# Eight of 32 pixel gathers moved from GpSimd's indirect loads to TensorE and VectorE

### What does this kernel compute?

```python
def _level(x, idx, W, b, p, gp):            # level 0: p = 1, gp = 16
    t = x.reshape(Bsz, C, h, p, h, p).transpose(0, 2, 4, 3, 5, 1).reshape(Bsz, h * h, p * p * C)
    t = t[:, idx]                            # the gather
    t = t.reshape(Bsz, h * h // gp, gp * p * p * C)
    return t @ W.T + b
...
outs = [_level(x, idx, W, b, p, GP) for idx, W, b, p in Ws]
outs = [outs[0]] + [_interp_linear(o, n_tokens) for o in outs[1:]]
h = concatenate(outs, axis=-1) @ Wf.T + bf   # 4 x 256 tokens of 192
h = h + attention(layernorm(h))              # 12 heads of 64
h = h + experts(layernorm(h))                # 8 experts, top 2, and a shared one
```

### What does the change do?

Half 1's last eight places are no longer loaded by GpSimd, which issues 24 gathers in place of 32. The pixels are loaded whole (`x0_raw`, 128 groups of 32 pixels, one group on each partition) and split into a high and a low part. A pixel number is taken apart into a coarse part (its group of sixteen pixels, 256 of them, two to a partition) and a fine one (which of the sixteen). TensorE spreads the coarse parts over all partitions, VectorE compares them with the partition's groups (`heat`), TensorE picks whole groups of sixteen by these one-hot columns (`pick_0`, two places in a unit, four units), and VectorE masks fifteen of the sixteen pixels and sums (`pick_fine`). The units of `pick_0` stand where `keep_busy` stood, or between the transposes and level 0 of half 0; the fourteen matmuls of `keep_busy` ahead of half 1 become eight. ScalarE's two copies of the attention weights, back to back before, are set ahead of half 0's copy and behind it.

```diff
--- before.py
+++ after.py
@@ -189,7 +189,7 @@
         wr_in = sem("wr_in")
         w2s_in = sem("w2s_in")
         idx12_in, x12_in = sem("idx12_in"), sem("x12_in")
-        EARLY = 11
+        EARLY = 3
         g0_in = [sem("g0_in_half0"), sem("g0_in_half1_early"), sem("g0_in_half1_last")]
 
         first_raw_in = [sem("first_raw_in_0"), sem("first_raw_in_1")]
@@ -205,6 +205,13 @@
         trash_zeroed = sem("trash_zeroed")
         added = [sem("added_0"), sem("added_1")]
 
...
@@ -284,6 +291,23 @@
 
         onehot = we[:].rearrange("p a c n -> p (a c n)")
 
+        BY_MATMUL = GP // 2
+        BY_DMA = GP - BY_MATMUL
+        FINE = 16
+        XC = FINE * B * CH
+        UNIT_BANK = (2, 6, 7, 1)
+        early_ws = ws[:].rearrange("p a n -> p (a n)")
+        spread = early_ws[:, 0:BY_MATMUL * P]
+        hot = early_ws[:, 1024:1024 + 2 * BY_MATMUL * P].rearrange("p (c n) -> p c n", c=2)
+        x0_hi, x0_lo = early_ws[:, 3072:3072 + 2 * XC], early_ws[:, 3456:3456 + 2 * XC]
+        all_ones = early_ws[:, 4224:4224 + P]
+        early_w2s = w2s[:].rearrange("p m d -> p (m d)")
+        x0_raw, masked = early_w2s[:, 0:2 * XC], early_w2s[:, 384:384 + 2 * XC]
+        fine_mask = early_w2s[:, 768:768 + BY_MATMUL * FINE]
+        fine_no = early_w2s[:, 896:896 + FINE]
+        coarse, whole, fine = (early_w2s[:, 912 + i * BY_MATMUL:912 + (i + 1) * BY_MATMUL] for i in range(3))
+        coarse_int = early_w2s[:, 936:936 + BY_MATMUL].bitcast(I32)
+
 
         wq_raw = (w2e[:].rearrange("p a m d -> p (a m d)"), wq_rest[:])
 
@@ -323,6 +347,7 @@
             sp.dma_start(idx12[:], ins["idx12"].broadcast_to((P, N1 + N2))).then_inc(idx12_in, 16)
             sp.dma_start(patch_no[:], ins["patch_no"]).then_inc(idx12_in, 16)
             sp.dma_start(x12[:], ins["x12"]).then_inc(x12_in, 16)
+            sp.dma_start(x0_raw, ins["x0"].rearrange("(p j) c -> p (j c)", p=P)).then_inc(x0_in, 16)
             for dst, src in ((ident, "ident"), (w2t, "w2t"), (w1t, "w1t"), (w0t, "w0t"), (i1m, "i1m"), (i2m, "i2m"),
                              (bcat, "bcat"), (wft, "wft"), (tri, "tri"), (iota8, "iota8"), (token_no, "token_no"),
                              (trash_no, "trash_no")):
@@ -380,7 +405,7 @@
             nc.gpsimd.memset(empty[:], 0.0).then_inc(empty_ready, 1)
             pool.wait_ge(idx_in, 16)
             for half in range(2):
-                for g in range(GP):
+                for g in range(BY_DMA if half else GP):
                     c = half * GP + g
                     nc.gpsimd.indirect_dma_start(out=g0[:, half, g, :], out_offset=None, in_=ins["x0"],
                                                  in_offset=bass.IndirectOffsetOnAxis(ap=idx0[:, c:c + 1], axis=0)).then_inc(g0_in[half + (c >= GP + EARLY)], 16)
@@ -581,6 +606,21 @@
             t.then_inc(pe_tok, 1)
             pick_1(range(7, 8))
 
+            for i in range(2):
+                pe.wait_ge(rows_ready, i + 1)
+                mm(bank[:, 1 + 2 * i, :], all_ones, spread[:, i * 512:(i + 1) * 512], start=True, stop=True).then_inc(rows_spread, 1)
+
+            def pick_0(u):
+
+                pe.wait_ge(hot_ready, u // 2 + 1)
+                for i in range(2):
+                    g = 2 * u + i
+                    terms = [(c, part) for part in (x0_lo, x0_hi) for c in range(2)]
+                    for n, (c, part) in enumerate(terms):
+                        t = mm(bank[:, UNIT_BANK[u], i * XC:(i + 1) * XC], hot[:, c, g * P:(g + 1) * P], part[:, c * XC:(c + 1) * XC],
+                               start=(n == 0), stop=(n == 3))
+                t.then_inc(units_done, 1)
+
             pe.wait_ge(tok_copied, STEP["o2"])
             for half in range(2):
                 mm(bank[0:EMB, 6 + half, :], o2s[:], i2m[:, half], start=True, stop=True).then_inc(pe_tok, 1)
@@ -589,21 +629,23 @@
                 for j in range(4 * half, 4 * half + 4):
                     t = nc.tensor.transpose(bank[:, 0, j * B * C1:(j + 1) * B * C1], x1p[:, j * P:(j + 1) * P], ident[0:B * C1, 0:B * C1])
             t.then_inc(turned, 1)
-            pe.wait_ge(tok_copied, STEP["i2_1"])
-            keep_busy(2)
+            pe.wait_ge(x0_split, 2)
+            pick_0(0)
             pe.wait_ge(grouped, 2)
             for b in range(B):
                 t = nc.tensor.transpose(bank[0:96, 1, b * P:(b + 1) * P], s1g[:, b], ident[:])
             t.then_inc(pe_tok, 1)
 
-            keep_busy(2)
+            pe.wait_ge(tok_copied, STEP["i2_1"])
+            pick_0(1)
             pe.wait_ge(tok_copied, STEP["t1"])
+            pe.wait_ge(hot_ready, 2)
             for q in range(2):
                 for c in range(2):
                     t = mm(bank[:, 3, q * EMB:(q + 1) * EMB], x1t[:, c, 2 * q:2 * q + 2].rearrange("p b t -> p (b t)"), w1t[:, c],
                            start=(c == 0), stop=(c == 1))
             t.then_inc(pe_tok, 1)
-            keep_busy(1)
+            pick_0(2)
             pe.wait_ge(tok_copied, STEP["o1"])
             for half in range(2):
                 for q in range(2):
@@ -630,11 +672,13 @@
 
             pe.wait_ge(grouped_0, 1)
             turn_half(0, 0, B)
+            pick_0(3)
             level_0(0, 0, B, "t0_0")
             pe.wait_ge(tok_copied, STEP["a_0"])
             fuse(0, (0, 1))
             pe.wait_ge(g0_in[1], 16 * EARLY)
-            keep_busy(14)
+            pe.wait_ge(units_picked, 3)
+            keep_busy(8)
             pe.wait_ge(grouped_0, 2)
             turn_half(1, 0, 1)
             keep_busy(1)
@@ -1062,8 +1106,8 @@
             grouped_rows(s1g[:], bank[:, 0, 0:8 * B * C1], 8).then_inc(grouped, 1)
             copied("t1", lambda: fn(x1t[:].rearrange("p c b t -> p b c t"), bank[0:96, 1, :].rearrange("p (b c t) -> p b c t", b=B, c=2), ACT.Copy))
             copied("o1", lambda: fn(o1s[:].rearrange("p q e -> p (q e)"), bank[:, 3, 0:2 * EMB], ACT.Copy))
-            sc.wait_ge(wqkv_in, 16 * KC)
-            for c in range(KC):
+            def copy_wq(c):
+                sc.wait_ge(wqkv_in, 16 * KC)
                 fn(wq[:, c], wq_raw[c], ACT.Copy).then_inc(wq_hi_ready, 1)
 
             def copy_half(step, half, first, end):
@@ -1080,8 +1124,10 @@
                 fn(h[:].rearrange("p (b i) d -> p i b d", i=2)[:, half, b:b + images],
                    bank[:, bk, place * D:(place + images) * D].rearrange("p (b d) -> p b d", b=images), ACT.Copy).then_inc(h_in, 1)
 
+            copy_wq(0)
             copy_half("t0_0", 0, 0, B)
             copy_level_0("a_0", 0, 0, B)
+            copy_wq(1)
             copy_h(1, 0, 0, 2)
             copy_half("t0_1a", 1, 0, 1)
             copy_level_0("a_1a", 1, 0, 1)
@@ -1307,8 +1353,48 @@
                     tt(cols(wq[TAIL:P, 1]), cols(wq_raw[1][TAIL:P]), cols(wq[TAIL:P, 1].bitcast(F32)), ALU.subtract).then_inc(wq_split, 1)
 
 
+            def spread_places():
+
+                places = idx0[:, GP + BY_DMA:2 * GP]
+                vec.wait_ge(idx_in, 16)
+                nc.vector.memset(all_ones.bitcast(F32), 1.0)
+                ts(whole, places, 1.0, None, ALU.mult)
+                ts(fine_no[:, 0:EXPERTS], iota8[:, 0], 0.0, None, ALU.add)
+                ts(fine_no[:, EXPERTS:FINE], iota8[:, 0], float(EXPERTS), None, ALU.add)
+                step(ts(coarse_int, places, 4, None, ALU.arith_shift_right))
+                step(ts(coarse, coarse_int, 1.0, None, ALU.mult))
+                for g in range(BY_MATMUL):
+                    x = ts(spread[:, g * P:(g + 1) * P], ident[:], coarse[:, g:g + 1], None, ALU.mult)
+                    if g % 4 == 3:
+                        x.then_inc(rows_ready, 1)
+                step(stt(fine, coarse, -float(FINE), whole, ALU.mult, ALU.add))
+                tt(fine_mask.rearrange("p (g j) -> p g j", j=FINE), fine_no.unsqueeze(1).to_broadcast([P, BY_MATMUL, FINE]),
+                   fine.unsqueeze(2).to_broadcast([P, BY_MATMUL, FINE]), ALU.is_equal).then_inc(x0_split, 1)
+                vec.wait_ge(x0_in, 16)
+                step(nc.vector.tensor_copy(x0_hi, x0_raw))
+                tt(x0_lo, x0_raw, x0_hi.bitcast(F32), ALU.subtract).then_inc(x0_split, 1)
+
+            def heat(i):
+
+                vec.wait_ge(rows_spread, i + 1)
+                for c in range(2):
+                    x = ts(hot[:, c, i * 512:(i + 1) * 512], bank[:, 1 + 2 * i, :], patch_no[:, 8 + c:9 + c], None, ALU.is_equal)
+                x.then_inc(hot_ready, 1)
+
+            def pick_fine(u):
+                vec.wait_ge(x0_split, 2)
+                vec.wait_ge(units_done, u + 1)
+                if u:
+                    vec.wait_ge(units_picked, u)
+                step(tt(masked.rearrange("p (n c) -> p n c", c=B * CH), bank[:, UNIT_BANK[u], 0:2 * XC].rearrange("p (n c) -> p n c", c=B * CH),
+                        fine_mask[:, 2 * u * FINE:2 * (u + 1) * FINE].unsqueeze(2).to_broadcast([P, 2 * FINE, B * CH]), ALU.mult))
```

(21 more changed lines are left out.)

### What did one profiled run look like?

The page is one execution under the profiler, slowest core; times in us unless marked ns, Lnnn a source line. Parts: engine busy times, 40 slices in busy tenths (PEclk is TensorE's granted clock), DMA queues, the critical chain, the costliest instruction groups (busy, mean ns, idle before and its releaser), DMA issues.

```text
span 398.7 us, 7396 instructions
## 1 busy us (share of the span) xinstructions
PE 361.0 (91%) x2567; PEld 304.5 (76%) x2567; DVE 238.9 (60%) x691; ACT 172.9 (43%) x463; POOL 147.7 (37%) x130
## 2 busy tenths in 40 slices
PE   0996896989999999999889998999999999999994
PEld 0654575867877787788568776899999999999994
DVE  1700466998487568757857879923375566665520
ACT  1145135677668757866753451101332232232231
POOL 6777201234356124200003025620545446446224
PEclk9998899899999999999999999999999999999999
DMA  7980000000445300000000001256446376373122
GB/s 194 337 318 5 2 1 2 1 2 2 122 172 200 137 0 0 0 2 1 0 2 2 1 13 67 93 153 229 165 108 222 84 245 206 90 255 77 15 20 25
DMA packets 14828, 35.57 MB, mean 89 GB/s; under 512 B 3728, under 2 KB 10368, under 8 KB 13520
## 3 DMA queue, kind: packets, MB, share of 16 engines
q1 hardware_dynamic: 8656, 24.73, 18.5%
q0 software_dynamic: 6144, 10.48, 10.6%
HBM read 27.48 MB, written 7.75 MB: 88 GB/s over the span
## 4 chain that ended last, share of the span: by engine, by line
PE 64%; DVE 14%; POOL 9%; issue 6%; ACT 5%; DMA 1%; DVEq 0%; ACTq 0%; POOLq 0%
PE bank L520 8%; POOL g L385 8%; PE bank L524 5%; PE bank L523 5%; PE bank L521 5%; PE bank L522 5%; PE bank L720 5%; PE bank L1002 4%; PE bank L692 4%; PE bank L704 4%; PE bank L915 4%; PE bank L805 4%; DVE wins L1617 2%; DVE negmax L1388 1%; PE bank L973 1%
## 5 line engine op out<-in xcount | busy, mean ns | idle before, releaser
L1200 ACT ACTIVATE gate<-bank 128x320 f32<-128x320 f32 (+1 forms) x60 | 28.1, 470 | 69.4 <-PE bank L524 69.3
L485 POOL DMA_INDIRECT out_tokens<-ye,wn x24 | 39.1, 1631 | 34.8 <-ACT ye L1235 21.2
L1520 DVE TENSOR_TENSOR he<-gate,bank 128x320 f32<-128x320 f32 x48 | 23.4, 488 | 45.5 <-PE bank L524 45.5
L1119 ACT ACTIVATE prob<-bank,negmax 128x256 f32<-128x256 f32 x96 | 44.5, 472 | 7.2 <-DVE negmax L1388 7.2
L1388 DVE TENSOR_REDUCE negmax<-bank 128x2 f32<-128x512 f32 x48 | 32.9, 686 | 11.3 <-PE bank L692 11.1
L1002 PE MATMUL bank<-w2e,he 128*128 128x192 f32 x192 | 34.8, 333 | 1.0 <-DVE ye L1655 1.0
L385 POOL DMA_INDIRECT g<-in_x,idx_s x32 | 31.2, 975 | 10.4 <-issue 9.4
L1002 PEld LDWEIGHTS bank<-w2e,he 128*128 128x128 f32 x192 | 30.8, 190 | 3.6 <-issue 2.6
L704 PE MATMUL bank<-ident,prob 128*128 128x128 f32 x192 | 29.8, 278 | 3.1 <-ACT prob_t L1128 3.0
L495 POOL TENSOR_SCALAR we<-raw 128x3072 fp32r<-128x3072 f32 x6 | 16.5, 2752 | 43.5 <-PE bank L524 38.6
L1396 DVE TENSOR_SCALAR prob<-prob,rinv 128x256 f32<-128x256 f32 x96 | 30.7, 362 | 1.7
(11 more groups left out here) (236 smaller groups left out, 892.9 us busy)
## 6 DMA issues: line engine op xcount, KB each, us to landing
raw<-in_w SPq DMA_DIRECT2D x8, 1536.0 KB, 7.1
w2e<-in_w SPq DMA_DIRECT2D x6, 576.0 KB, 6.8
slots_in<-empty POOLq DMA_DIRECT2D x4, 645.0 KB, 3.6
xd<-slots_in SPq DMA_DIRECT2D x8, 258.0 KB, 6.8
raw<-in_w POOLq DMA_DIRECT2D x4, 384.0 KB, 3.5
w2e<-in_wqkv SPq DMA_DIRECT2D x1, 1152.0 KB, 7.6
wq_rest<-in_wqkv SPq DMA_DIRECT2D x1, 1152.0 KB, 9.9
w2e<-in_w POOLq DMA_DIRECT2D x2, 576.0 KB, 5.5
```

Source lines behind the costliest of these rows:

```text
L485: nc.gpsimd.indirect_dma_start(out=out, out_offset=bass.IndirectOffsetOnAxis(ap=wn[0:rows, par, s, 1:2].bitcast(I32), axis=0), in_=ye[0:ro ...
L1119: last = fn(prob[:, at, half], bank[:, at, half * TOK:(half + 1) * TOK], ACT.Exp, bias=negmax[:, at, half:half + 1], accum_out=rowsum[:, a ...
```

### What were the times without the change?

| what | value |
|---|---|
| device time, median of 3 runs (lowest to highest) | 400.47 us (399.74 to 401.24) |
| the profiled execution: its time; its span in the trace | 400.77 us; 398.7 us |
| busy share of the span: TensorE, VectorE, ScalarE, GpSimd | 91%, 60%, 43%, 37% |
| share of GpSimd's gathers (L385) in the chain that ended last, whole span | 8% |
| the same share in the chain of the first 75 us | 40.4% |

### Did it help?

Faster: a run takes 1.5% less time than it did.

The changed kernel takes 393.9 us (median of 4 runs, 393.88 to 394.28) against 400.11 us before (4 runs, 399.36 to 401.24): a ratio of 0.9845, 95% interval 0.9819 to 0.987, so 6.2 us less. The span of the profiled execution went from 398.7 to 391.9 us.

A forecast was written before the change was run, and what follows sets the result against it. GpSimd's gather row was taken to bound the kernel until attention; removing eight gathers saves 9.9 us, but TensorE then limits half 1's gain to 3.4 to 5.3 us, passed on to the end: 396.0 us, range 393.8 to 399.0.

The forecast's parts named there:

- Eight gathers are 9.9 us, and the last of 24 lands near 35 us: GpSimd's gather row before attention: removing eight gathers at 1.24 us saves 9.9 us; the last of 24 lands near 35 us.
- The worry that VectorE's new work slows the gathers to 36 or 37 us: GpSimd's gather row: the last gather might land at 36 to 37 us if VectorE's added work slows the issue.
- VectorE has room: VectorE before half 0's regroup: idle 10.49 us; four comparisons under 2.8 us, each unit's mask and sum somewhat over 1 us.
- The picks cost TensorE 4 to 5 us: TensorE before half 1: four units at 0.75 to 1.1 us each, plus the spreading, make about 4 to 5 us.
- TensorE then sets the start of half 1: Start of half 1: TensorE, no longer the gather row, sets it, giving a gain of 3.4 to 5.3 us of the 9.9.
- Half 0 is fused near 38 us as before, or later, then 2.0 to 3.0 us of unread matmuls, so half 1 begins at 40 to 42 us: TensorE up to half 1's first transpose: half 0 fused near 38 us, eight unread matmuls, transpose at 40 to 42, not 45.35.
- Everything behind shifts by the same amount: Layer norm, attention and experts after half 1: they wait for no load this would outrun, so shift by 3.4 to 5.3 us.

### Why was the prediction right, and which term was mis-sized?

The main cause is the earlier end of GpSimd's row of pixel loads, 24 indirect gathers in place of 32: the second half of the level-0 tokens (half 1) has its pixels and is regrouped at 34.9 us in place of 45.0. With the eight loads put back into the changed kernel, half 1 waiting for them behind fourteen unread matmuls (those of `keep_busy`, whose result nobody reads) as in the kernel before, and all else of the change kept, it took 401.1 us, a ratio of 1.0015 (0.999 to 1.004) to the kernel before; without them it takes 393.9, a ratio of 0.9845.

- *Eight gathers are 9.9 us, and the last of 24 lands near 35 us.* Right: half 1's regroup waited for the data until 34.86 us, 10.2 us earlier than before. The worry that VectorE's new work slows the gathers to 36 or 37 us did not come true: while it compared and masked, a gather took 0.94 to 0.95 us, as before, and while it prepared the places none took over 1.01. The Trainium skill's page "Perfetto Trace Analysis", section "DMA Instruction — SWDGE (GPSIMD)", says that such an instruction ends in the profile when the descriptors are made, not when the data are there; the trace agrees, as the last gather before took 0.94 us and its data were there 2.36 us after its start.
- *VectorE has room.* Right, though its work was more than forecast: the four comparisons took 2.73 us (forecast under 2.8) and a mask and its sum 1.4 us (forecast somewhat over 1), but preparing the places for the comparisons and splitting the pixels, from 17.0 to 20.6 us, stood in no term; all of it is 11 us. Half 0's regroup came 1 us later and nobody waited for it.
- *The picks cost TensorE 4 to 5 us.* Right: the four units and the spreading took 4.2 us in the chain (1.07, 0.88, 0.93, 0.88 and 0.46).
- *TensorE then sets the start of half 1.* Right: half 1's first transpose followed the unread matmuls without a wait, 2.8 us after the regroup was done. Those eight matmuls now stand in the chain themselves, with 1.8 us; whether fewer of them would still hold the clock no run shows. In the kernel before without the eight loads and with its fourteen unread matmuls, half 1 lay ready for 6.3 us, and only 397.2 us came out.
- *Half 0 is fused near 38 us as before, or later, then 2.0 to 3.0 us of unread matmuls, so half 1 begins at 40 to 42 us.* This term was mis-sized: half 0 was fused by 36.2 us, the unread matmuls took 2.0 us, the low end, and half 1 began at 37.9 us, a gain of 7.5 us where 3.4 to 5.3 were forecast. Two things were left out. ScalarE's copies of the attention weights, 2.1 us each, stood both ahead of half 0's copy; with one set behind, that copy started at 32.0 in place of 33.2 us (with the two back to back again in the changed kernel, at 32.9). And the forecast kept the slow pace of the fuses before (2.7 us for half 0's first two images), which was that of half the clock: before, TensorE paused for 2.01 and 0.78 us, and the granted clock then fell, to a mean of 0.59 from 35 to 40 us. With the pause closed, it stayed at 1.00 and the same fuses took 1.6 us. The Trainium skill's page "TensorE: Matmul & The Clock Gate", section "HAM oscillation — how this bites in real kernels", tells of a kernel in which a wait for loads between two bursts of matmuls drops the clock, so that the next burst starts slow. The rows agree in kind: without the eight loads and the picks, and with eight unread matmuls, the mean clock from 35 to 40 us was 0.66 with the pauses of 2.01 and 0.78 us, and 1.00 with the copies set apart and pauses of 0.68 and 0.78.
- *Everything behind shifts by the same amount.* Nearly: the shift was 7.46 us at the start of attention and 6.66 us at 79 us, where a stretch of low clock in attention lasted longer in the profiled execution; at the end of the span it was 6.8 us. So the forecast gain of 4.5 us met 6.2 measured, and the time of 393.9 us lay 0.1 us inside the range: half 1's start was forecast 2 to 4 us too late, and part of that was given back. That it still lay inside is luck: with the whole 7.46 us it would have been some 393 us, below the range.

How the parts act together: the copies' order alone on the kernel before gave 400.1 us against 400.2, no gain. The kernel before with the eight loads left out, nothing in their place and eight unread matmuls took 396.7 us (395.8 to 397.7) against 401.0; with the order added, 392.8. In the traces, half 1 began at 40.43 us in the one and at 36.90 in the other. An earlier half 0 counts only when the loads no longer decide.

### What carries over to other kernels?

When a row of loads is shortened, the next limit is what had hidden in its shade: read the other engines' rows up to that point, with what they would do if their order or clock were better, for their times before had slack that nobody had to mind. A pace read from a stretch of low clock is not that of the changed kernel if the change fills the pause that lowered it. And a reordering worth nothing by itself (400.1 us against 400.2) can be worth some 3 us (the next stage began at 36.90 in place of 40.43 us, 0.6 us of it an earlier start) beside the part that makes its stage the limit.

### What did the hardware show?

- A pause of 0.68 or 0.65 us and one of 0.78 us soon after left the clock at 1.00 (two kernels); pauses of 2.01 and 0.78 us in the same place were followed by a fall in each of the three kernels that had them.
- The stretch of low clock early in attention follows the same pause (1.96 us) with the same instructions in both kernels, and lasted longer after the change: in the last two of four stretches of 2 us the clock was 0.88 and 1.00 before, and 0.50 and 0.65 after. The lead over the kernel before was 0.8 us less behind it. In the changed kernel with the copies back to back, the clock was 1.00 throughout that part, after the same pause, and 0.50 from 206 to 212 us instead, where the lead fell by 2.5 us. What decides this was not tried.
- GpSimd's gathers took 1.02 us in place of 0.94 while VectorE made the one-hot columns of the other levels from SBUF (11 to 15 us, before), and 0.94 to 0.95 us while it compared from PSUM, masked and summed (22 to 34 us, after). That what VectorE reads is the reason was not tried.
